# Pass one of an image pipeline: the copy of the ranks moved to step 30, the end's sum of squares, root and scaling one step later

**Profiler page.** One profiled execution on the slowest core, in us unless ns is written; L12 is line 12 of the kernel. 1 busy time (PEld: TensorE's weight loads), 2 busy tenths in 40 slices (PEclk: granted clock), 3 DMA queues, 4 the chain that ended last, 5 costly groups with the idle time before them and its releaser, 6 DMA issues. The chain is left out here.

```text
span 17330.8 us, 183376 instructions
## 1 busy us (share of the span) xinstructions
PE 12722.0 (73%) x51055; PEld 6036.9 (35%) x51055; DVE 14499.9 (84%) x19156; ACT 8967.6 (52%) x16380; POOL 12386.1 (71%) x10756
## 2 busy tenths in 40 slices
PE   6777777777777777777777646777777777777776
PEld 3333333333333333333333312333333333333333
DVE  5888888888888888888888755888888888898888
ACT  4555655555555555565565534444444444444443
POOL 3777777777777777777777744777777777777776
PEclk9999998999989999999999866888888888888887
DMA  2333333333333333333333334666666666666665
GB/s 55 93 96 98 96 98 98 97 94 97 102 93 93 99 98 96 96 98 98 97 99 94 91 89 137 185 185 185 185 185 185 186 186 187 189 188 184 187 185 155
DMA packets 1297935, 2234.90 MB, mean 129 GB/s; under 512 B 713341, under 2 KB 759125, under 8 KB 1284629
## 3 DMA queue, kind: packets, MB, share of 16 engines
q1 hardware_dynamic: 896022, 1090.20, 24.4%
q0 software_dynamic: 368640, 1076.24, 21.6%
q10 hardware_dynamic: 32256, 56.64, 1.1%
HBM read 1493.27 MB, written 275.76 MB: 102 GB/s over the span
## 5 line engine op out<-in xcount | busy, mean ns | idle before, releaser
L1616 POOL DMA_INDIRECT G<-corners,idx x5184 | 4960.2, 957 | 2043.1 <-issue 1544.5
L1376 POOL TENSOR_TENSOR hc<-h,crep 128x768 f32<-128x768 f32 x2304 | 4179.6, 1815 | 2328.0 <-DVE h L1153 1331.3
L1137 DVE TENSOR_TENSOR ps<-dxr,ps 128x768 f32<-128x768 f32 x2304 | 2186.7, 949 | 1161.5 <-PE ps L748 1147.4
L1153 DVE TENSOR_TENSOR_SCAN h<-decay,carry,ps 128x768 f32<-128x768 f32 x1536 | 2776.8, 1808 | 146.5 <-ACT decay L968 86.6
L759 PE MATMUL ps<-hc,sel 128*96 128x512 f32 (+1 forms) x6144 | 2555.6, 543 | 371.7 <-POOL hc L1376 213.9
L968 ACT ACTIVATE decay<-dtr,a_neg 128x768 f32<-128x768 f32 x2304 | 2117.7, 926 | 332.4 <-DVE h L1153 316.9
L748 PE MATMUL ps<-bq,pick 128*128 128x512 bf16 (+1 forms) x4608 | 1241.2, 354 | 1041.1 <-DVE h L1153 803.9
L1905 DVE TENSOR_TENSOR G<-G,ps 128x1152 f32<-128x1152 f32 (+1 forms) x1152 | 1725.0, 1497 | 0.0
L759 PEld LDWEIGHTS ps<-hc,sel 128*96 128x96 f32 x6144 | 1012.8, 180 | 1615.0 <-issue 1199.5
L1647 PE MATMUL ps<-cols_t,w_def 128*96 128x384 f32 x3456 | 1365.2, 557 | 178.4 <-ACT prow L1835 172.3
L865 PE MATMUL ps<-xcp,w_local 128*96 128x384 f32 x3456 | 1421.8, 533 | 40.7 <-POOL xcp L1350 39.2
(11 more groups left out here) (243 smaller groups left out, 23746.6 us busy)
## 6 DMA issues: line engine op xcount, KB each, us to landing
crep<-c_rows SPq DMA_DIRECT2D x3072, 96.0 KB, 2.3
dtr<-rel SPq DMA_DIRECT2D x2304, 96.0 KB, 2.2
dxr<-one_e SPq DMA_DIRECT2D x2304, 96.0 KB
corners<-prow SPq DMA_DIRECT2D x1536, 72.0 KB
G<-corners,idx POOLq DMA_INDIRECT x5184
x_in<-in_x SPq DMA_DIRECT2D x32, 864.0 KB
local_all<-local_c ACTq DMA_DIRECT2D x192, 144.0 KB
sim<-sorted_rows SPq DMA_DIRECT2D x32, 864.0 KB, 6.0
```

What stands on the lines that cost most here:

```text
L1137: dve.tensor_tensor(drive, dxr[:, q % 2, cg, :], drive, ALU.mult).then_inc(S["s_drive"], 1)
L1153: dve.tensor_tensor_scan(along(h[:, v % HR, :], k), along(decay[:, v % 3, :], k), along(wide(bank_of("step", v % STEPS), P), k), first, AL ...
L1376: pool.tensor_tensor(hc[:, v % HC, :], h[:, v % HR, :], crep[:, g % CRING, :], ALU.mult).then_inc(S["s_weighted"], 1)
L1616: pool.indirect_dma_start(M["G"][:, slot(g), k, :], None, table(r), bass.IndirectOffsetOnAxis(M["idx"][side(r)][:, t, k:k + 1], 0)).then_i ...
```

**Timings so far.**

- time, median of 3: 17326.09 us
- profiled execution, its time and span: 17332.46 us, span 17330.8 us
- VectorE busy: 14499.9 us, 84%
- TensorE busy (matmuls): 12722.0 us, 73%
- GpSimd busy: 12386.1 us, 71%
- ScalarE busy: 8967.6 us, 52%
- copies into `rank_e` in pass one: 32, from 333.2 to 10063.8 us
- one such copy: 384 ns median
- sum of squares, VectorE: 32 times, 1942 ns median

**Reference program.**

```python
x_conv = silu(dwconv3x3(in_proj(ln_c(x))))             # per image, 96 x 2304
sim = cosine(x_conv, x_conv at the centre pixel)       # 2304
sort_idx = argsort(-sim); inv_idx = argsort(sort_idx)  # ranks
xs = [x_conv in sorted order, and reversed]            # two directions
h[l] = exp(dt*A) * h[l-1] + dt * x * B                 # 16 states a channel
y = sum over states (C * h) + D * x                    # both directions added
y = take_along_axis(y, inv_idx)                        # back to pixel order
y = (y - mean(y)) / sqrt(var(y) + 1e-5) * gamma + beta # over channels
```

**Change tried.** The copy of the ranks stands at step 30 instead of 17. The sum of squares on VectorE goes from step 18 to 19, the root on ScalarE from 19 to 20 and its last part on VectorE from 20 to 21, the three scalings on ScalarE from steps 21, 22, 23 to 22, 23, 24. The square at step 17 and the turns at steps 23, 24, 25 stay.

```diff
 E_NORM = 17
+KEEP = 30
 E_BACK = (23, 24, 25)
...
                     act.activation(unit[:, 0:NT, :], ended, ACT.Square).then_inc(S["e_sq"], 1)
-                if n == 2:
+                if n == 3:
                     act.wait_ge(S["e_var"], past("e_var") + 1)
                     step(act.activation(M["inv_y"][:], M["var_y"][:], ACT.Ln, bias=Wt["eps5"][:], scale=1.0 / C))
                     step(act.activation(M["inv_y"][:], M["inv_y"][:], ACT.Exp, scale=-0.5))
                     act.activation(M["sq_y"][:], M["inv_y"][:], ACT.Square).then_inc(S["e_root"], 1)
-                if 4 <= n < 4 + NSC:
+                if 5 <= n < 5 + NSC:
                     act.wait_ge(S["e_inv"], past("e_inv") + 1)
-                    for t in range(TPS * (n - 4), TPS * (n - 3)):
+                    for t in range(TPS * (n - 5), TPS * (n - 4)):
                         m = act.activation(ended[:, t, :], ended[:, t, :], ACT.Copy, scale=M["root_y"][:, t:t + 1])
                     m.then_inc(S["e_norm"], 1)
...
-                if n == 1:
+                if n == 2:
                     dve.wait_ge(S["e_sq"], past("e_sq") + 1)
                     dve.tensor_reduce(var_y[:], unit[:, 0:NT, :], AX.X, ALU.add).then_inc(S["e_var"], 1)
-                if n == 3:
+                if n == 4:
                     dve.wait_ge(S["e_root"], past("e_root") + 1)
...
-                if Sc and s == E_NORM:
+                if Sc and s == KEEP:
                     if E:
                         dve.wait_ge(S["e_gather"], past("e_gather") + 16 * NT)
```

**Forecast.** The prediction took the lap's chain to go through VectorE around step 17. Losses of 1.1 to 2.2 us a lap, times 30 laps, gave 33 to 66 us slower, some 50 us likeliest: 17375 us, range 17315 to 17425 us.

**Effect.** New time over old: 1.005, so close to no change.

The kernel after takes 17414.91 us, the median of 8 runs (17401.12 to 17426.67), against 17327.52 us for the kernel before in the same runs (17313.49 to 17344.66): 1.005 times as long, 95% interval 1.0039 to 1.0061, so 87 us slower. The profiled execution took 17414.19 us with a span of 17412.5 us; VectorE is busy for 14544.8 us of it, 44.9 us more than before, and GpSimd for 12388.4 us, 2.3 us more. The instruction count is the same, 183376.

A forecast was written before the change was run, and what follows sets the result against it.

The forecast's parts named there:

- the wait changes its name: Before scan 18: VectorE's 4.5 us gather wait goes, but it then stands about 5 us until ScalarE's decay of step 18.
- Scan 18 1.5 us earlier: At step 18: scan 18 starts at about 3166.4 instead of 3167.88, 1.5 us earlier.
- a gap of 0.7 us: Ahead of the moved sum of squares: B for step 19 comes only at 3168.93, opening some 0.7 us.
- 1.1 to 1.4 us late at scan 21: Steps 18 to 21: the lap is 1.1 to 1.4 us late by scan 21.
- The copy, counted as 0.38 us owed later: VectorE's copy of the ranks: its 0.38 us is owed later in the lap, where VectorE has no idle time.
- the third scaling: ScalarE at step 24, beside the output copy: its decay for step 25 comes later, adding up to another microsecond.
- little is won back: Later steps of the lap: VectorE is nearly always busy, so little of the loss is recovered; no size given.
- The strongest way to the other side: Later steps close up and the lap keeps scan 18's 1.5 us: 17281 us; chance of over 0.2% faster 0.14.

**Why the prediction was right about the direction and too low on the size.**

I forecast 17375 us (17315 to 17425), 49 us slower than the 17326.09 us of before. The time measured lies inside the range, 10 us from its end, but the sum behind it, 1.1 to 2.2 us in each of 30 laps or 33 to 66 us, does not hold the 87 us: it has the copy too small and nothing for what the copy sets off. That the time fell inside the range is owed to the range's width and not to the sum. Below, "us a lap" is how much the start of VectorE's multiply of each step falls behind the kernel before in these steps, as the mean of 29 laps of the traces.

**The main cause.** The change makes the kernel 87 us slower (17414.91 against 17327.52 us), about 3.06 us in each of 29 laps, 2.81 of them for two reasons of VectorE's own. The sum of squares, 1.94 us, stood in a pause that VectorE has in any case ahead of scan 18, and was moved to step 19, where VectorE is needed: with only the sum put back to step 18 and all else as in the change, steps 17 to 26 went from 1.62 us a lap late to 0.26 us early, and the kernel took 17362.88 us. And the copy of the ranks, nearly free at step 17, takes 1.15 us at step 30, where it is held until a GpSimd multiply ends, and delays all behind it by 1.19 us a lap: with only the copy put into VectorE's pause at step 18, the kernel took 17361.42 us and that loss was gone. Steps 31 to 36 add 0.48 us and the rest of the lap takes 0.24 off. What the change seemed to win, VectorE's wait of 4.5 us a lap for the gather, was not there to be won, as ScalarE stood waiting for the same gather in front of the decay that VectorE needs next.

**That the wait changes its name: right.** I said that VectorE would run scan 17 and the multiply of step 18 early and then stand about 5 us until ScalarE's decay of step 18. It stands 5.07 us. Moving the copy alone to step 30 took VectorE's wait for the gather away and won 0.30 us a lap in steps 17 to 26, while the kernel as a whole got slower, 17373.66 us. Moving ScalarE's square one step later, behind the decay, in the full change brought 17303.93 us, 111 us less than the full change, so it was ScalarE's program order that kept the 4.5 us. Of what the laps then win by the multiply of step 19, 6.27 us, 1.46 us are left at step 26 and 0.44 us at the lap's end.

**Scan 18 1.5 us earlier, then a gap of 0.7 us while VectorE waits for the B that TensorE replicates, and 1.1 to 1.4 us late at scan 21: right, at the upper end.** In the lap shown, which runs 19.96 us behind that of before up to scan 16, scan 18 is 1.51 us early, the gap is 0.72 us, and scan 21 starts at 3200.85, which less the offset is 3180.89 against 3179.47: 1.42 us late. The two rows, after and before:

```profile
3200.85 1.80 DVE L1154 TENSOR_TENSOR_SCAN h<-decay,carry,ps 128x768 f32<-128x768 f32 x1
```

```profile
3179.47 1.81 DVE L1153 TENSOR_TENSOR_SCAN h<-decay,carry,ps 128x768 f32<-128x768 f32 x1
```

The sum up to there was not clean: I had set the sum of squares and the copy against what scan 18 wins, 1.94 + 0.38 - 1.5 or 0.8 us, and added the gap, but the copy is due only at step 30. Without it the working gives 1.94 - 1.5 + 0.7, or 1.14 us. And a full microsecond for the scalings on top of 1.1 to 1.4 us makes up to 2.4 us a lap, not the 2.2 that I took, with the copy still to come.

**The copy, counted as 0.38 us owed later: the term that was most mis-sized.** It costs 1.19 us a lap (steps 30 to 31), three times as much: 29 x 0.81 is 23 us more. I took its length from a place where GpSimd's multiply had 0.34 us left and nothing came behind it. At step 30 the copy starts 0.70 us into a multiply of GpSimd of 1.81 us, and ends with it. All 32 copies of this kernel end 0.03 to 0.04 us behind a GpSimd instruction. The Trainium skill's page "SBUF — State Buffer", in the section "SBUF: two separate sides", calls the SBUF port pair that VectorE and GpSimd share an exclusive lock, which the one that starts first keeps for the whole instruction, while the other fully blocks; of VectorE's operations it says this for those in a 2-port mode, which uses that pair too, and those with two SBUF inputs. If the copy runs in a 2-port mode, which no trace here tells, it would by that rule end with the GpSimd instruction under way; at step 30 the trace agrees (3242.12 and 3242.08).

**That the third scaling, one step nearer to the steps in which TensorE turns the scaled rows, adds up to a microsecond: it fell.** From the multiply of step 22 to that of step 26 the laps lose 0.26 us in the full change. With root and scaling late but the sum of squares in its old place, steps 17 to 26 were 0.26 us early, nearly the 0.30 of the kernel in which they were not late at all. VectorE's waits for TensorE ahead of steps 23 to 25 add up to 2.41 us after and 2.44 us before. So the later root and scalings cost nothing that these figures can tell from zero.

**That little is won back: right, and some more is lost, for which the sum had no term.** Steps 31 to 36 add 0.48 us a lap, 14 us in 29 laps. In the lap shown it is TensorE at step 32: its local convolution ran behind a wait of 3.94 us for GpSimd's tie (the tile `tie`, by which equal similarities are ranked) and took 2.52 us for four matmuls where it took 1.51 us before, and VectorE waited for TensorE in step 33. From the kernel after:

```profile
3252.52 0.16 PE L850 MATMUL ps<-one,tie 128*128 128x1 bf16 x1 [3.94 <-POOL tie L1342]
...
3252.85 2.52 PE L866 MATMUL ps<-xcp,w_local 128*96 128x384 f32 x4
...
3256.04 0.96 DVE L1138 TENSOR_TENSOR ps<-dxr,ps 128x768 f32<-128x768 f32 x1 [0.88 <-PE ps L749]
```

and the same place in the kernel before:

```profile
3230.35 1.51 PE L865 MATMUL ps<-xcp,w_local 128*96 128x384 f32 x4
...
3232.55 0.94 DVE L1137 TENSOR_TENSOR ps<-dxr,ps 128x768 f32<-128x768 f32 x1
```

The difference is TensorE's granted clock. In the kernel after, TensorE is busy for only 0.58 us of the 4.50 us from 3248.00 to 3252.50, with the full clock granted (1.00 of 2.4 GHz). From 3252.50 to 3256.20 the granted clock is 0.60 on average, so for most of that time the lower of its two levels, 1.2 GHz. In the kernel before, TensorE is busy without a pause from 3226.00 to 3230.00 at 0.50, and has 1.00 from 3230.00 to 3233.00, where the same matmuls run. Over 29 laps of each kernel the traces show nothing in between: where the four matmuls take 1.51 us, step 32 lasts 4.30 us, and where they take longer, 4.72 to 5.66 us. They take longer in 3 laps of the kernel before, in 26 of the full change and in 24 with the copy alone moved, in 12 with the sum of squares put back, in 11 with the square moved too, and in none of the three others with the copy at step 17 or 18. So the copy at step 30 sets this loss off, and with the sum of squares put back it nearly vanishes (0.01 us) as fewer laps meet the low clock. Which of TensorE's pauses decides it in a lap was not isolated. The rest of the lap from step 36 on, which moved by -0.3 to +0.5 us a lap from edit to edit, stays open.

**The strongest way to the other side.** I gave 17281 us if the later steps closed up and the lap kept the 1.5 us of scan 18. They did not close up: between the multiply of step 19 and that of step 22 VectorE has no pause in the lap shown, so nothing absorbs the moved sum of squares.

**What to carry to other kernels.**

When two engines wait for the same event, ask for each what stands behind its wait in its own program order; taking the wait from one of them alone wins nothing if the other one's next instruction is needed by the first. Work that stands in a pause is free only there: before moving it, look for the pause in its new place, and estimate its length by what runs beside it there and not by what it takes where it is now. A small VectorE instruction beside a GpSimd instruction should be budgeted at the length of that instruction, and at several if GpSimd works without gaps.

**What the runs showed of the hardware that I had not expected.**

VectorE's small SBUF instructions can be held for more than one GpSimd instruction. The copy of 18 int32 a partition took 0.38 us (median) at the end of a GpSimd multiply, 1.15 us when it started early in one, at step 30, and 3.85 us at step 18, when it started in the first of three GpSimd instructions that ran back to back. The root's first part on 18 elements took 1.73 us in the kernel before, and 4.97 us across three GpSimd instructions in the full change with ScalarE's square one step later too; its second part took 0.18 us there with GpSimd idle. All but the last end within 0.05 us of the end of a GpSimd instruction; so do all 256 copies in the eight traces, and in the two long cases it is the end of the third one. The Trainium skill's page "SBUF — State Buffer", in "Who interferes with whom", has the loser of the shared port pair blocked for the whole instruction of the one that issued first, where VectorE is in a 2-port mode or takes two inputs from SBUF, as the root does; the copy at step 30 agrees, and in the two long cases the measurement differs: the VectorE instruction had started within the first GpSimd instruction, and the second and third still went ahead of it. The sum of squares, with one SBUF input, took 1.94 to 1.95 us in all of them. The hold is read from the coincidence of the ends. No run took GpSimd's work away from beside the copy, but the root gives the comparison: 59 of its 512 parts in the eight traces started with no GpSimd arithmetic under way and were not held, among them both parts of the last lap of every kernel, and they took 0.18 us.

Because of this a stretch can get tighter when it gets earlier: with the square one step later too, scan 18 and 19 ran ahead, GpSimd's work closed up, and the root behind it went from 3.29 us (1.73 + 1.56) to 5.15 us (4.97 + 0.18).
